# Two-layer graph network on one core: expert rows finished in their slots and read back; second layer's keys ahead of the pairs, query inversion in thirds

## The chip, the cores and the metric

One core of a Trainium2 chip runs the whole program. The metric is the device time of one execution in microseconds. The kernel before has a median of 1796.41 us in three runs (1795.48 to 1797.03).

## What is computed

`reference(x, src, dst, ...)` takes 3125 rows of 256 floats and 50000 edges sorted by destination, and applies two layers. Each layer adds two branches to the rows, and then the output of a mixture of experts:

```python
xn = _layernorm(x)
x = x + _L0_gnn_ref(xn, W_self, W_neigh, src, dst) + _L0_mix_ref(xn[None], ...)[0]
x = x + _L0_ffn_ref(_layernorm(x)[None], ...)[0]
xn = _layernorm(x)
x = x + _L1_gnn_ref(xn, edge_index, W, b) + _L1_mix_ref(xn[None], ...)[0]
x = x + _L1_ffn_ref(_layernorm(x)[None], ...)[0]
```

- First graph branch: the 32 largest of each row of `xn @ W_neigh` are kept, gathered by `src`, summed by `dst` and divided by the number of edges.
- First experts: 32 experts of hidden width 64. Each row goes to the expert with the largest logit; `relu(relu(row @ W1 + b1) @ W2 + b2)` is added to it.
- Second graph branch: with `deg` counting a loop of each node to itself, `agg = sum over edges and loops of xn[row] * dinv[row] * dinv[col]`, then `agg @ W.T + b`.
- Second mixing branch: linear attention. `q` and `k` go through `elu + 1`, `context = k^T v`, and `attn = (q @ context) * D_inv` with `D_inv = 1 / max(q . sum(k), 1e-6)`.

All is fp32.

## The kernel before

The 3125 rows lie in SBUF as `X`, 25 tiles of 128 rows, worked on in 5 chunks of 5 tiles. Each row of `X` has four more columns for its scale, its shift, a probability and its number (`C_RS`, `C_NM`, `C_PRB`, `C_ID`). The program is written out by hand for each engine; semaphores order the engines, and each engine and each DMA queue goes through its own list in order.

**Pairs.** Both layers sum messages by destination in the same way. POOL gathers the edges' source rows from a table in DRAM, 8 gathers of 128 rows to a group, 49 groups, into a ring of 7 groups (`fetch`, L504). A *pair* is a group with one tile of 128 destinations that occurs in it; there are 73 in a layer. For each pair DVE makes 8 one-hot tiles `oh` (L933), PE multiplies them with the group's rows (L1438, 16 matmul records for one pair), and DVE adds the sum of the pair before to `acc` (L937). The one-hot tiles have room for one pair, in two halves, so DVE is at most one pair ahead. The list of pairs is cut into segments; `segment(...)` on PE and on DVE runs the pairs of one stretch between other work of the layer, and both start it with register loads of where it begins and ends.

**First layer's experts.** Rows are normed, routed, and scattered by POOL into slots in DRAM, one block of 128 slots per expert and part of an expert, 56 blocks (L529). `turn` runs 8 blocks in two halves of 4: SP loads rows and expert weights (`load`, L392 and L395, 192.5 KB of weights for a block), PE transposes the rows (L1572), multiplies into the hidden layer (L1578) and the outputs (L1584), ACT copies (L768) and rectifies (L772), DVE rectifies the outputs (L1248) and SP stores them to `yslots` in DRAM (`store`, L400). SP loads the next turn's rows and weights when a turn's outputs are in PSUM. There are 7 turns.

**Way into the second layer.** POOL gathers each row's expert output back (L536, 25 gathers). `whole_rows(1)` on DVE adds it (L858) and takes mean and variance (L833, L836); ACT writes the row normed and scaled by `dinv` into `acc` (L665), which is both the table's row and the start of the row's sum; SP stores it to `table[1]` (L371). When all five chunks are stored, POOL begins the second layer's gathers.

**Second layer's pair stage.** First come five chunks of keys and values: PE transposes normed rows (L1321), runs one segment, multiplies keys and values (L1327), runs two segments, and multiplies keys by values (L1448). Between them ACT makes exponents and values (L675 to L679) and DVE the keys (`features`, L972) after the second segment, and `keys_values` adds to `KV` (L978). Then come five chunks of queries: PE multiplies the queries (L1420), runs a segment, multiplies the normaliser (L1420 again), runs a segment, waits for `b_q_scaled`, multiplies the result (L1520) and runs two segments; the last segment of the last chunk is long (15 groups). DVE clamps (L1103), inverts (L1104) and multiplies (L1107) 1280 columns at once, adds a bias row (L1110), and later adds the result to `X` (L1114):

```python
do(v.tensor_scalar(flat(ex), ps[:, 0:KD * CN], 1e-6, None, ALU.max))
do(v.reciprocal(flat(ex), flat(ex)))
for j in range(CT):
    q = slice(j * D, (j + 1) * D)
    i = v.tensor_tensor(QT[:, q], QT[:, q], flat(ex)[:, q], ALU.mult)
i.then_inc(S["b_q_scaled"], 1)
```

After the last pair, DVE adds the last sum (L1125) and frees the aggregation: transposes, weights, routing and the second experts, which the change leaves alone.

## Time and profile before

| | |
|---|---|
| median of three runs | 1796.41 us |
| profiled execution, its own time / its span | 1796.49 / 1794.7 us |
| busy: PE, DVE, POOL, ACT | 75%, 46%, 49%, 21% of the span |
| mean granted TensorE clock | 0.854 of full speed |
| 742 to 850 us: first layer's experts | PE 82, DVE 18, ACT 30, POOL 0 us busy; DMA share 0.75 |
| 850 to 900 us: way into the second layer | PE 0, DVE 24, ACT 18, POOL 25 us busy |
| 900 to 1097 us: pairs with keys and values | PE 146, DVE 47, ACT 38, POOL 149 us busy |
| 1097 to 1318 us: pairs with queries | PE 168, DVE 137, ACT 15, POOL 157 us busy |
| 1318 to 1428 us: last stretch of pairs | PE 108, DVE 63, POOL 69 us busy |

How to read the rows further down: a row of the timeline gives the start in us from the span's start, the time in us that the row covers, the engine, the line of the kernel, the operation with its output and input, how many instructions the row merges (xN), and in brackets the engine's idle time before it and what ended that. A row of the chain of waits gives start, us and what ran. SPq is the queue of DMA issues on SyncE. "issue" is time in which an engine waited for nothing that the profile shows, such as register loads.

### The profile page before, as it was taken

The numbers are of one execution on the slowest core, as the hardware profiler recorded it, in microseconds if no ns is written. First come the engines' busy times: TensorE is split into PE (matmuls) and PEld (weight loads), VectorE is DVE, ScalarE is ACT, GpSimd is POOL, SyncE is SP. The second block draws the span as 40 slices with busy tenths as digits, with TensorE's granted clock in tenths as the row PEclk, the third lists the DMA queues.
The fourth block names the chain that finished last, engine by engine and source line by source line (L and its number), as shares of the span: only waits on it lengthen the run. The fifth ranks groups of instructions, "written<-read, shape, count | busy, mean of one in ns | idle before, by whom it ended". The sixth has DMA issues, their size and how long they took to land.

```text
span 1794.7 us, 24470 instructions
## 1 busy us (share of the span) xinstructions
PE 1339.2 (75%) x5630; PEld 1043.3 (58%) x5631; DVE 828.4 (46%) x2765; ACT 377.5 (21%) x594; POOL 882.5 (49%) x922
## 2 busy tenths in 40 slices
PE   4778788878889954287067887777879983399996
PEld 3657567656667743176045555566667772176674
DVE  7974565555545575021412224665565443023314
ACT  3422222122210051032322120000000041224331
POOL 2137777777777601300577777776667302301011
PEclk8989899989999955587568898898889985699998
DMA  8523333333343300586434343343233102524320
GB/s 309 221 69 116 105 118 117 103 118 104 104 135 103 87 1 18 162 251 216 136 120 134 120 134 119 118 118 104 86 91 104 56 1 98 173 73 134 111 82 22
DMA packets 103888, 205.99 MB, mean 115 GB/s; under 512 B 18560, under 2 KB 66127, under 8 KB 102812
## 3 DMA queue, kind: packets, MB, share of 16 engines
q0 software_dynamic: 42768, 115.15, 21.6%
q1 hardware_dynamic: 61068, 90.26, 15.0%
q8 instruction: 19, 0.31, 0.1%
q14 instruction: 33, 0.27, 0.0%
HBM read 161.04 MB, written 45.86 MB: 115 GB/s over the span
## 4 chain that ended last, share of the span: by engine, by line
PE 61%; DVE 16%; issue 7%; ACT 4%; POOL 4%; DVEq 3%; SPq 2%; DMA 2%; POOLq 0%; ACTq 0%
PE ps L1438 26%; PE ps L1622 6%; PE ps L1611 6%; PE ps L1420 4%; PE ps L1327 2%; DVE TE L1104 2%; POOL slots L529 2%; DVE Wk L1002 2%; PE ps L1520 2%; PE ps L1554 2%; DVE m L999 2%; PE ps L1353 2%; PE ps L1321 2%; PE ps L1534 1%; POOL ring L536 1%
## 5 line engine op out<-in xcount | busy, mean ns | idle before, releaser
L504 POOL DMA_INDIRECT ring<-table,src x784 | 752.5, 960 | 271.4 <-issue 249.3
L1438 PE MATMUL ps<-ring,oh 128*128 x2336 | 583.4, 407 | 107.5 <-DVE oh L933 93.9
L1438 PEld LDWEIGHTS ps<-ring,oh 128*128 128x128 f32 x2336 | 466.1, 204 | 219.8 <-issue 149.0
L933 DVE TENSOR_SCALAR oh<-iota,dst 128x128 f32 x1168 | 258.9, 308 | 351.3 <-PE ps L1438 252.3
L546 POOL DMA_INDIRECT out_dram<-Wk,oidx x32 | 31.5, 985 | 209.9 <-DVEq L1275 188.4
L1622 PE MATMUL ps<-ring,acc 128*128 128x256 f32 (+1 forms) x512 | 112.7, 381 | 0.8 <-ACT acc L801 0.8
L1611 PE MATMUL ps<-xT,ring 128*128 128x489 f32 x256 | 108.7, 584 | 1.1 <-issue 1.1
L1622 PEld LDWEIGHTS ps<-ring,acc 128*128 128x128 f32 (+1 forms) x512 | 94.4, 186 | 17.2 <-ACT acc L801 1.5
L1321 PE MATMUL ps<-ident,XN 128*128 128x128 f32 x200 | 35.9, 346 | 91.1 <-ACT XN L592 58.7
L1257 DVE TENSOR_TENSOR Wk<-ps,lng 128x768 f32<-128x768 f32 x7 | 6.7, 958 | 192.7 <-PE ps L1622 192.7
L1321 PEld LDWEIGHTS ps<-ident,XN 128*128 128x128 f32 x200 | 32.1, 187 | 92.1 <-issue 66.3
L536 POOL DMA_INDIRECT ring<-yslots,gidx x25 | 25.5, 1019 | 119.6 <-DMA yslots<-TE 112.3
L1611 PEld LDWEIGHTS ps<-xT,ring 128*128 128x128 f32 x256 | 49.6, 194 | 56.0 <-issue 55.5
L529 POOL DMA_INDIRECT slots<-X,sidx x25 | 24.6, 986 | 106.9 <-DVEq L1241 99.5
L529 POOL DMA_INDIRECT slots<-acc,sidx x25 | 25.6, 1024 | 96.6 <-DVEq L1224 89.2
L801 ACT ACTIVATE acc<-ps,b 128x489 f32<-128x489 f32 x64 | 42.8, 668 | 141.1 <-PE ps L1611 140.9
L1520 PE MATMUL ps<-wm,Kb 128*128 128x256 f32 x100 | 33.6, 512 | 46.3 <-DVE Kb L1107 46.3
L1248 DVE TENSOR_SCALAR Wk<-ps 128x1024 f32<-128x1024 f32 x7 | 8.6, 1225 | 116.0 <-PE ps L1584 116.0
L1572 PE MATMUL ps<-ident,ring 128*128 128x128 f32 x64 | 13.2, 373 | 64.2 <-DMA ring<-ew_dram 59.0
L937 DVE TENSOR_TENSOR acc<-acc,ps x146 | 61.0, 417 | 0.2
L1520 PEld LDWEIGHTS ps<-wm,Kb 128*128 128x128 f32 x100 | 26.4, 270 | 53.6 <-issue 48.2
L1572 PEld LDWEIGHTS ps<-ident,ring 128*128 128x128 f32 x64 | 10.4, 193 | 67.0 <-issue 67.0
(301 smaller groups left out, 1754.6 us busy)
## 6 DMA issues: line engine op xcount, KB each, us to landing
ring<-w_dram SPq DMA_DIRECT2D x16, 1024.0 KB, 7.2
ring<-table,src POOLq DMA_INDIRECT x784, 2.8
slots<-acc SPq DMA_DIRECT2D x4, 1792.0 KB, 8.2
xT<-xnT_d SPq DMA_DIRECT2D x10, 640.0 KB, 4.6
ring<-ew_dram SPq DMA_DIRECT2D x32, 192.5 KB, 2.7
acc<-ew_dram SPq DMA_DIRECT2D x24, 192.5 KB, 2.7
xnT_d<-xT SPq DMA_DIRECT2D x7, 640.0 KB, 3.9
slots<-acc SPq DMA_DIRECT2D x4, 1040.0 KB, 10.7
```

Of the source, the lines that this page charges most:

```text
L504: gp.indirect_dma_start(ring4[:, g % R, j, 0:D], None, table[L], bass.IndirectOffsetOnAxis(ap=src[:, t:t + 1], axis=0)).then_inc(slot_in[g ...
L529: gp.indirect_dma_start(slots[L], bass.IndirectOffsetOnAxis(ap=sidx[:, t:t + 1], axis=0), XALL[:, t, :] if L == 0 else X[:, t, :], None, b ...
L536: gp.indirect_dma_start(YB[:, t, :], None, yslots, bass.IndirectOffsetOnAxis(ap=gidx[:, t:t + 1], axis=0)).then_inc(back[t // CT], 16)
L801: ac.activation(h1[:, m, :], ps[:, (2 + m % 4) * B:(2 + m % 4) * B + CAP], ACT.Relu, bias=b11[:, e * MT + m:e * MT + m + 1]).then_inc(S["f ...
L933: i = v.tensor_scalar(oh[:, j, :], iota[:, bass.ds(w128, P)], dst[:, bass.ds(g4 + j, 1)], None, ALU.is_equal)
L937: v.tensor_tensor(r, r, ps[:, bass.ds(((n + n0 + 1) % 2) * B + 6 * B, AP_)], ALU.add).then_inc(S["added"], 1)
L1321: i = tp(ps[:, at + k * CN + j * P:at + k * CN + (j + 1) * P], srcb[:, j, k * P:(k + 1) * P], ident[:])
L1420: i = mm(ps[:, m * CN + a0:m * CN + a1], stationary(q, m), moving(q)[:, a0:a1], start=q == k(m)[0], stop=q == k(m)[-1])
L1438: i = mm(ps[:, bass.ds(((n + n0) % 2) * B + 6 * B, AP_)], oh[:, j, :], ring[:, bass.ds((g % R) * (GT * AP_) + j * AP_, AP_)], start=j == 0 ...
L1520: i = mm(o_, QT[:, q * CN + j * P:q * CN + (j + 1) * P], Mx[:, q, :], start=q == 0, stop=q == 1)
L1611: i = mm(ps[:, (2 + m % 4) * B:(2 + m % 4) * B + CAP], w11[:, s, k, m * P:(m + 1) * P], xb1T[:, k, 0:CAP], start=k == 0, stop=k == KD - 1)
L1622: i = mm(ps[0:rws, at:at + D], h1[:, m, t * P:t * P + rws], w21[:, s, m, :], start=m == 0, stop=m == MT - 1)
```

## The change

1. **Experts finish their rows.** `X` itself, with its four columns, is scattered to the slots (so slots have 260 columns), and `dinv` is computed before that and lies in the column `C_PRB`. In a turn ACT norms the slots' rows (`slot_rows`) before PE transposes them. DVE then finishes the row: `grown` rectifies the output, adds the row, takes mean and variance; `sent` makes the scale and writes the row normed and multiplied by `dinv` beside it. POOL scatters both, 512 columns a row, to `both` in DRAM by row number. The gather back, the table store and `yslots` are gone. SP's loads are written out turn by turn, rows two turns ahead, weights one.
2. **Read back.** SP reads `X` and then the running sums `acc` from `both`. The second layer's gathers read the left halves of the rows of `both` (`src` is doubled). `returned_rows` takes the chunks' statistics.
3. **Outputs read first.** DVE takes `grown` of both halves of a turn before `sent` of both. PE transposes the first half into other banks and waits for the outputs' reader only at the second half.
4. **Keys and values ahead of pairs.** PE multiplies chunk 0's keys and values before its first pair, and those of chunk c + 1 after the last segment of chunk c. DVE's `features` moves ahead of the second segment.
5. **Inversion in thirds.** Three stretches of 427, 427 and 426 columns with a segment between; PE's three segments lie ahead of its wait for `b_q_scaled`.

```diff
@@ SP
+                        sp.dma_start(X[:, c * CT:c * CT + n, 0:D], both[c * CN:c * CN + n * P, D:2 * D].rearrange("(j p) f -> p j f", p=P)).then_inc(x_in[c], 16)
...
+                        sp.dma_start(a3[:, c * CT:c * CT + n, 0:D], both[c * CN:c * CN + n * P, 0:D].rearrange("(j p) f -> p j f", p=P)).then_inc(S["sums_begun"], 16)
...
+                    load_rows(0)
+                    load_experts(0)
+                    load_rows(1)
+                    load_experts(1)
+                    for q in range(TURNS - 2):
+                        sp.wait_ge(S["e_rows"], 2 * q)
+                        load_rows(q + 2)
+                        sp.wait_ge(S["e_y_in_psum"], 2 * q + 3)
+                        load_experts(q + 2)
@@ POOL
-                    for h in range(2):
-                        gp.wait_ge(e_put[h], 16 * (NB0 // TURN0) + 16)
-                    for t in range(NT):
-                        gp.indirect_dma_start(YB[:, t, :], None, yslots, bass.IndirectOffsetOnAxis(ap=gidx[:, t:t + 1], axis=0)).then_inc(back[t // CT], 16)
+                    gp.tensor_tensor(src[:], src[:], src[:], ALU.add).then_inc(S["src_doubled"], 1)
+                    for u in range(2 * TURNS):
+                        gp.wait_ge(S["e_rows"], u + 1)
+                        for k in range(Q0):
+                            gp.indirect_dma_start(both, bass.IndirectOffsetOnAxis(ap=eidx[:, u % 4, k:k + 1], axis=0), both0[u % 4][:, k, :], None,
+                                                  bounds_check=N - 1, oob_is_err=False).then_inc(e_sent[u % 4], 16)
@@ ACT
+                    def slot_rows(q, h):
+                        ac.wait_ge(ex_in[q % 3][h], 16 * (q // 3 + 1))
+                        if q:
+                            ac.wait_ge(S["e_rows_transposed"], 2 * q + h - 1)
+                        b = xb0(q, h)
+                        for k in range(Q0):
+                            i = ac.activation(xn0[h][:, k, :], b[:, k, 0:D], ACT.Identity, scale=b[:, k, C_RS:C_RS + 1], bias=b[:, k, C_NM:C_NM + 1])
+                        i.then_inc(S["e_normed"], 1)
@@ DVE
+                    v.wait_ge(S["sums_begun"], 16 * (NC + 1))
                     n0 = v.snap(v.value_load(bi_row[0:1, NG - 1:NG], min_val=NG, max_val=MAXN))
...
                         segment(L, c * KPARTS, n0, 0, 1)
+                        features(c, False)
                         segment(L, c * KPARTS, n0, 1, 2)
-                        features(c, False)
                         segment(L, c * KPARTS, n0, 2, 3)
                         keys_values(c)
...
+                        thirds = (0, 427, 854, KD * CN)
+                        def inverse(k):
+                            q = slice(thirds[k], thirds[k + 1])
+                            do(v.tensor_scalar(flat(ex)[:, q], ps[:, q], 1e-6, None, ALU.max))
+                            do(v.reciprocal(flat(ex)[:, q], flat(ex)[:, q]))
+                            return v.tensor_tensor(QT[:, q], QT[:, q], flat(ex)[:, q], ALU.mult)
...
+                        inverse(0)
+                        segment(L, c * parts + at0, n0, 2, 3)
+                        inverse(1)
+                        segment(L, c * parts + at0, n0, 3, 4)
+                        inverse(2).then_inc(S["b_q_scaled"], 1)
...
+                    def grown(u):
+                        q, h = u // 2, u % 2
+                        if u >= 4:
+                            v.wait_ge(e_sent[u % 4], 16 * Q0 * (u // 4))
+                        v.wait_ge(S["e_y_in_psum"], u + 2)
+                        y = ps[:, (6, 0)[h] * B:(6, 0)[h] * B + Q0 * D].rearrange("p (s f) -> p s f", f=D)
+                        do(v.scalar_tensor_tensor(both0[u % 4][:, :, D:2 * D], y, 0.0, xb0(q, h)[:, :, 0:D], ALU.max, ALU.add))
+                        v.sem_inc(S["e_y_written"], 1)
+                        for k in range(Q0):
+                            i = v.bn_stats(st0[:, h, k, :], both0[u % 4][:, k, D:2 * D])
+                        do(i)
...
+                    def sent(u):
...
+                        v.wait_ge(S["e_sd"], u + 1)
+                        do(v.reciprocal(sc0[:, h, 1, :], sc0[:, h, 0, :]))
...
+                        for k in range(Q0):
+                            i = v.tensor_scalar(both0[u % 4][:, k, 0:D], both0[u % 4][:, k, D:2 * D], sc0[:, h, 1, k:k + 1], sc0[:, h, 2, k:k + 1], ALU.mult, ALU.add)
+                        i.then_inc(S["e_rows"], 1)
+
+                    for q in range(TURNS):
+                        grown(2 * q)
+                        grown(2 * q + 1)
+                        sent(2 * q)
+                        sent(2 * q + 1)
@@ PE
+                    rows_turned(0)
+                    products(0)
+                    with pe.Fori(0, NC - 1) as c:
+                        segment(L, c * KPARTS, n0, 0, 1)
+                        segment(L, c * KPARTS, n0, 1, 2)
+                        outer_product(c)
+                        rows_turned(c + 1)
+                        segment(L, c * KPARTS, n0, 2, 3)
+                        products(c + 1)
...
-                        segment(L, c * parts + at0, n0, 1, 2)
+                        segment(L, c * parts + at0, n0, 1, 4)
                         held("b_q_scaled", c + 2)
```

On POOL, between the scatter to the slots and the second layer's gathers, the program of before has:

```order
L529 DMA slots<-acc,sidx 7168x256 x25
L536 DMA ring<-yslots,gidx 128x256 x25
L479 TENSOR_LOAD bi_row
L479 ISA x2
L504 DMA ring<-table,src 128x256 x56
```

and the changed one (`both` is the DRAM array of finished rows, `eidx` the row numbers):

```order
L556 DMA both<-ring,eidx 3125x512 x12
L556 DMA both<-acc,eidx 3125x512 x4
L556 DMA both<-ring,eidx 3125x512 x8
L501 TENSOR_LOAD bi_row
L501 ISA x2
L526 DMA ring<-both,src 128x256 x56
```

The 25 gathers behind the last turn are gone; 56 scatters of 512 columns stand within the turns, the last ones ahead of the gathers.

On SP, behind the last expert load or store and ahead of the stores of transposed rows, the program of before has:

```order
L400 DMA yslots<-Wk 128x4x256
L400 DMA yslots<-TE 128x4x256
L371 DMA table<-acc 128x5x256 x5
L372 UNCONDITIONAL_BRANCH
L372 ISA
L329 ISA
L329 DMA xnT_d<-xT 256x1x640
```

and the changed one:

```order
L419 DMA ring<-ew_dram 128x385
L389 DMA X<-both 128x5x256 x4
L389 DMA X<-both 128x4x256
L390 DMA X<-both 53x256
L394 DMA acc<-both 128x5x256 x4
L394 DMA acc<-both 128x4x256
L395 DMA acc<-both 53x256
L396 UNCONDITIONAL_BRANCH
L396 ISA
L345 ISA
L345 DMA xnT_d<-xT 256x1x640
```

Stores of outputs and of the table went, and twelve loads from `both` came.

On DVE, in a query chunk of the second layer, the program of before has, after the second segment's pairs:

```order
L1103 TENSOR_SCALAR TE<-ps 128x1280
L83 ISA
L1104 RECIPROCAL TE<-TE 128x1280
L83 REGISTER_ALU
L1107 TENSOR_TENSOR Kb<-Kb,TE 128x256 x5
```

and the changed one, with what follows the first third:

```order
L1146 TENSOR_SCALAR TE<-ps 128x427
L84 ISA
L1147 RECIPROCAL TE<-TE 128x427
L84 REGISTER_ALU
L1148 TENSOR_TENSOR Kb<-Kb,TE 128x427
L965 ISA
L965 TENSOR_LOAD seg_row
L965 ISA x2
L967 UNCONDITIONAL_BRANCH
L967 ISA
L968 TENSOR_LOAD pair_row
```

The next segment's register loads now come after a third of the inversion, and its one-hot tiles after them.

## Rows read from the trace of the kernel before

**Rows 1.** The page, its head.

```profile
span 1794.7 us, 24470 instructions
```

**Rows 2.** Timeline, the experts' first turn and the last turn's first outputs.

```profile
743.69 4.19 SPq L395 DMA_DIRECT2D ring<-ew_dram  x4
...
760.37 2.05 PE L1578 MATMUL ps<-Kb,ring 128*64 128x128 f32 x16
...
764.50 1.23 DVE L1248 TENSOR_SCALAR Wk<-ps 128x1024 f32<-128x1024 f32 x1 [51.83 <-PE ps L1584]
...
846.39 1.23 DVE L1248 TENSOR_SCALAR Wk<-ps 128x1024 f32<-128x1024 f32 x1 [11.92 <-PE ps L1584]
```

**Rows 3.** Windows: us, busy PE, PEld, DVE, ACT, POOL, clock, DMA share, GB/s.

```profile
783.60:797.20 13.60, 11.83 (x62) 10.59 (x61) 2.45 (x2) 3.26 (x9) 0.00 (x0) 0.75 0.89 280
...
912.00:940.00 28.00, 22.67 (x62) 15.06 (x63) 6.01 (x21) 4.33 (x7) 21.30 (x23) 0.80 0.37 107
```

**Rows 4.** Timeline, from the experts' last store to the first pair.

```profile
853.19 0.99 POOL L536 DMA_INDIRECT ring<-yslots,gidx  x1 [112.26 <-DMA yslots<-TE]
...
900.52 0.94 POOL L504 DMA_INDIRECT ring<-table,src  x1 [14.54 <-issue]
...
912.67 6.18 PE L1438 MATMUL ps<-ring,oh 128*128 x16 [10.29 <-POOLq L513]
```

**Rows 5.** Timeline of PE, second chunk of keys and values.

```profile
949.62 6.48 PE L1438 MATMUL ps<-ring,oh 128*128 x16 [4.05 <-DVE oh L933]
955.93 8.74 PE L1327 MATMUL ps<-wqkv,xT 128*128 128x512 f32 x20
964.51 3.64 PE L1438 MATMUL ps<-ring,oh 128*128 x16
972.70 5.19 PE L1438 MATMUL ps<-ring,oh 128*128 x16 [4.55 <-DVE oh L933]
...
985.28 5.42 PE L1438 MATMUL ps<-ring,oh 128*128 x16 [4.06 <-DVE oh L933]
```

**Rows 6.** Timeline, DVE and PE in one query chunk.

```profile
1205.40 8.15 DVE L1104 RECIPROCAL TE<-TE 128x1280 f32<-128x1280 f32 x1 [0.15 <-DVE TE L1103]
1213.70 1.77 DVE L1107 TENSOR_TENSOR Kb<-Kb,TE 128x256 f32<-128x256 f32 x5
...
1215.77 7.36 PE L1520 MATMUL ps<-wm,Kb 128*128 128x256 f32 x20 [9.71 <-DVE Kb L1107]
...
1219.30 1.71 DVE L933 TENSOR_SCALAR oh<-iota,dst 128x128 f32 x8 [2.16 <-issue]
```

**Rows 7.** Chain of waits: first and last query chunk, last stretch of pairs.

```profile
1280.53 4.32 PE ps L1420 x16
...
1318.53 1.52 PE ps L1438 x7
```

**Rows 8.** Timeline of PE, first query chunk and the aggregation's first transposes.

```profile
1099.62 7.40 PE L1420 MATMUL ps<-xT,wqkv 128*128 128x512 f32 x16 [0.98 <-ACT wm L696]
...
1428.19 1.31 PE L1321 MATMUL ps<-ident,acc 128*128 128x128 f32 x10 [1.11 <-DVEq L1127]
```

**Rows 9.** Timeline, operations like those of a changed turn.

```profile
773.22 1.12 ACT L772 ACTIVATE Hs<-ps,acc 64x128 f32<-64x128 f32 x4 [0.87 <-PE ps L1578]
...
774.78 3.72 PE L1584 MATMUL ps<-acc,Hs 65*128 65x256 f32 x16
...
780.27 1.15 PE L1572 MATMUL ps<-ident,ring 128*128 128x128 f32 x8 [1.77 <-DVE TE L1248]
...
861.13 1.49 DVE L858 TENSOR_TENSOR X<-X,ring 128x1280 f32<-128x1280 f32 x1 [11.29 <-DMA ring<-yslots,gidx]
...
862.02 1.42 POOL L536 DMA_INDIRECT ring<-yslots,gidx  x1 [0.30 <-issue]
862.66 1.73 DVE L833 BATCH_NORM_STATS2 st<-X 128x6 f32<-128x256 f32 x5
...
893.33 2.56 ACT L665 ACTIVATE acc<-X,nm,rs 128x256 f32<-128x256 f32 x5 [0.85 <-DVE nm L864]
```

More of the change, by code:

```diff
@@ L45 @@
 STAIL = CAP - (ST - 1) * P
+TURNS = NB0 // TURN0
 MT = F1 // P
@@ L97, in build @@
         xnT_d = dr("xnT_d", [P, KD, NP])
-        table = [dr("table0", [NP, D]), dr("table1", [NP, D])]
-        slots = [dr("slots0", [NB0 * P, D]), dr("slots1", [XB1, XW])]
-        yslots = dr("yslots0", [NB0 * P, D])
+        table0 = dr("table0", [NP, D])
+        both = dr("both", [N, 2 * D])
+        table = [table0, both.rearrange("n (a f) -> (n a) f", a=2)]
+        slots = [dr("slots0", [NB0 * P, XW]), dr("slots1", [XB1, XW])]
         X = sb("X", [P, NT, XW])
@@ L279, in build @@
         x_in = [ctx.enter_context(nc.semaphore(f"x_in{c}")) for c in range(NC)]
-        back = [ctx.enter_context(nc.semaphore(f"back{c}")) for c in range(NC)]
         table_put = [ctx.enter_context(nc.semaphore(f"table_put{h}")) for h in range(2)]
@@ L397, in store @@
-                    def store(q):
-                        for h in range(2):
-                            held("e_y_written", q * 2 + (h + 2))
-                            sp.dma_start(yslots[bass.ds(q * (TURN0 * P) + h * (Q0 * P), Q0 * P), :].rearrange("(s p) f -> p s f", p=P),
-                                         y0[h].rearrange("p (s f) -> p s f", s=Q0)).then_inc(e_put[h], 16)
-                    load(0, 0)
-                    with sp.Fori(0, NB0 // TURN0 // 2) as i:
-                        for p in range(2):
-                            q = i * 2 + p
-                            held("e_y_in_psum", q * 2 + 1)
-                            load(q + 1, 1 - p)
-                            store(q)
@@ L755, in _ @@
                     agg_turned(0)
+                else:
+                    ac.wait_ge(S["deg_ready"], 1)
+                    ac.activation(sdeg[:], deg[:], ACT.Sqrt, bias=ones[:, 0:1]).then_inc(S["deg_sd"], 1)
                 root(2 * L + 1, 0)
@@ L773, in turn @@
                             i.then_inc(S["e_hidden_written"], 1)
-                    with ac.Fori(0, NB0 // TURN0 // 2) as i2:
-                        for p in range(2):
-                            turn(i2 * 2 + p, p)
-                    turn(NB0 // TURN0 - 1, 0)
+                        if q + 1 < TURNS:
+                            for h in range(2):
+                                slot_rows(q + 1, h)
+                    for h in range(2):
+                        slot_root(2 * TURNS - 2 + h)
@@ L868, in whole_rows, with returned_rows, spread2, scales2 @@
                         v.sem_inc(S["x_scales_ready"], 1)
+            def returned_rows():
+                def spread2(c):
+                    v.wait_ge(x_in[c], 64 if c == NC - 1 else 32)
+                    for j in range(CT):
+                        i = v.bn_stats(st2[:, c % 2, j, :], rows(c, j))
+                    do(i)
+                    for j in range(CT):
+                        i = v.bn_aggr(mv2[:, c % 2, j, :], st2[:, c % 2, j, :])
+                    i.then_inc(S["stat"], 1)
+                def scales2(c):
+                    v.wait_ge(S["stat_sd"], 2 * NC + c + 1)
+                    q = slice(c * CT, (c + 1) * CT)
+                    do(v.reciprocal(rs[:, q], sd2[:, c % 2, :]))
+                    v.scalar_tensor_tensor(nm[:, q], mv2[:, c % 2, :, 0], -1.0, rs[:, q], ALU.mult, ALU.mult).then_inc(S["stat_rs"], 1)
+                spread2(0)
+                for c in range(1, NC):
+                    spread2(c)
+                    scales2(c - 1)
+                scales2(NC - 1)
             v.wait_ge(S["start_set"], 2)
-            whole_rows(0)
+            whole_rows()
             v.memset(KV[:], 0.0).then_inc(S["a_kv_cleared"], 1)
@@ L1178, in _ @@
                 whole(1)
+                if L == 0:
+                    v.wait_ge(S["deg_sd"], 1)
+                    v.wait_ge(S["ids_placed"], 2)
+                    do(v.reciprocal(dinv, sdeg[:]))
                 for c in range(NC):
@@ L1563, in _ @@
                 if L == 0:
-                    def turn(q, p, full):
+                    for q in range(TURNS):
+                        p = q % 2
                         for h in range(2):
-                            if h == 0:
-                                held("e_y_written", q * 2 + 1)
-                            pe.wait_ge(e_in[p][h], full)
-                            pe.sem_inc(S["idle_t"], 1)
-                            for s in range(Q0):
+                            if h == 1:
+                                pe.wait_ge(S["e_y_written"], q * 2 + 1)
+                            pe.wait_ge(S["e_normed"], q * 2 + (h + 1))
+                            for k2 in range(Q0):
@@ L1586, in turn @@
+                            for k2 in range(Q0):
+                                i = mm(ps[:, (6, 0)[h] * B + k2 * D:(6, 0)[h] * B + (k2 + 1) * D], h0[0:F0 + 1, h, k2 * P:(k2 + 1) * P],
+                                       wb0(p, h)[0:F0 + 1, k2, KD * F0:KD * F0 + D], start=True, stop=True)
                             i.then_inc(S["e_y_in_psum"], 1)
-                    per = 16 * (Q0 + 1)
-                    with pe.Fori(0, NB0 // TURN0 // 2) as i2:
-                        for p in range(2):
-                            turn(i2 * 2 + p, p, (i2 + 1) * per)
@@ L1592, in _ @@
-                    turn(NB0 // TURN0 - 1, 0, (NB0 // TURN0 // 2 + 1) * per)
                 else:
```

223 lines of the change are left out of this document (112 added, 111 removed).

## The prediction

> **What bounds the kernel now.** I read the page first, then the timeline around the end of the first layer's experts, then the timeline of PE, DVE and POOL in the second layer's pair stage, and last the chain of waits there. The profiled execution spans 1794.7 us [rows 1]; its own time is 1796.5 us, against a median of 1796.4 us of the runs shown, so the sum below can be set against either.
>
> The expert stage runs seven turns. The DVE row on the first half's outputs stands at 764.50 in the first turn and at 846.39 in the last [rows 2]: 81.9 us for six turns, 13.65 us each. In [rows 3] the DMA engines are 0.89 busy there at 280 GB/s, which makes 315 GB/s at full share. After the last outputs the way back is serial: store, wait, 25 gathers (POOL waited 112.26 us for this store), add, norm, table store; POOL's first gather of the second layer starts at 900.52 and PE's first pair at 912.67 [rows 4]. So 66.3 us pass from 846.39 to the first pair, most of it with PE idle.
>
> In the pair stage POOL gathers from 900.52 on, but PE and DVE, by turns, set the end. Per chunk of keys and values PE idles twice, 4.05 and 4.55 us, for one-hot tiles that DVE makes only after another job, and the pair behind such a gap takes 6.48 or 5.19 us where one in steady work takes 3.64 [rows 5]. One chunk is 35.7 us long (949.62 to 985.28). In the query chunks the reciprocal of 8.15 us stops DVE and PE waits 9.71 us for its product [rows 6]. Four such chunks last from 1099.62 to 1280.53, 45.2 us each, and the last stretch of pairs begins at 1318.53 [rows 7, 8]. The aggregation's transposes start at 1428.19, 1.11 us after the last pair [rows 8].
>
> **The change part by part.**
>
> *First turn.* SP now issues both row loads, then eight weight loads. Rows come first, so normalising and transposing lie beside the weight loads (4.19 us for four issues [rows 2]). The first half's weights should be there at about 750.5 (742.3, two row issues of 0.65, four weight issues of 4.2, some 2.7 to land) and the second half's near 755, against 760.37 when PE starts on the second half now. I take 4.4 us: the first outputs at 760.1 instead of 764.5. Bounds: 0 and 6.
>
> *Six turns.* Each engine's load per turn, with the durations of [rows 9]: DVE does per half one pass over 1024 elements (1.2, from 1.49 for 1280), four statistics and four aggregates (1.7 by four fifths of 1.73 and some 0.4), and about six short ones and four passes of 256 (2.4): 5.5, so 11 us a turn. ACT: eight norm passes (2.56 for five, so 4.1), two copies, eight rectified tiles (1.12 for four) and two roots: 9. POOL: eight scatters at 0.95 to 1.0 plus 0.30 of issue: 10 to 10.4. SP: eight weight issues of 1.05 and two others: 9.7; its stores are gone. PE: transposes 1.15 per half, hidden 2.05, outputs 3.72 for both: 10.1. DMA: 1.58 MB of weights, 1.06 MB of rows, 446 valid rows of 2 KB: 3.55 MB, at 315 GB/s 11.3 us. The chain through one turn is: first outputs, DVE on both halves until the second is read (4.6), transposes 1.15, copy 1.1, hidden 2.05, then the first outputs again (1.9): 11.6 with the waits between. Nothing is above 12, much is near it: I take **12.2 us**, between 11.6 (that chain) and 16 (all of it in each other's way). Gain 6 x 1.45 = 8.7. The last turn's outputs then stand at 833.3.
>
> A scatter's price is the doubtful one, since POOL and DVE did not run together here before. In [rows 9] one gather took 1.42 us, the one that overlapped DVE's addition of two SBUF tiles; its neighbours take 0.95 to 0.99 [rows 4]. Were all eight like it, POOL would need 13.8 us a turn, 9.6 us more in all. The Trainium skill, "GPSIMD Engine Reference", section "Specifications", says that GpSimd shares its SBUF interface with VectorE and that an instruction with two SBUF inputs contends; the added large passes have one SBUF input, so by that rule 0.95 stands and the sum stays as it is. The row of 1.42 agrees with it.
>
> *From the last outputs to the first pair.* From 833.3: DVE is through both halves' statistics at +6.6 and scales them until +9.0 and +11.4; POOL sends eight tiles from +9.0 on, the last lands near +21.5. Gone are the store, the 25 gathers, the additions and the table store. POOL's gathers may start at +22 (855, 45 us sooner). But new is that X and the running sums come back from DRAM: 12 loads, 6.4 MB, beside gathers that take 0.37 of the DMA engines at 107 GB/s [rows 3]. The rest of 0.63 is 198 GB/s: 32 us, to +55.5. DVE waits for the sums before it makes the first one-hot tile; clearing, register loads (2.16 of issue in [rows 6]) and four tiles bring the first pair to about +61, against 66.3 now. **Gain 5.4**, and by then chunk 0's keys and values are done as well. Bounds of the reload: 20 us (all 315 GB/s) and 60 us (no more than the gathers' own 107).
>
> *Keys and values ahead of the pairs.* The gap of 4.05 and the slow pair behind it (6.48 - 3.64 = 2.8) go at four chunk borders: 27 us. The products of chunk 0 (8.7 [rows 5]) are done in the idle time before: 8.7. The other gap stays: after one pair DVE still waits for ACT's values. Chunk 0's gap shrinks by some 3, and I take 3 off for what was hidden: **36**; bounds 8.7 and 39.
>
> *Inversion in thirds.* A third costs 8.15/3 + 1.49/3 + 1.77/3 and two gaps, 4.1 us; the register loads that follow (2.16 of issue) overlap only a little, and a first half of tiles is 0.9: PE, which has some 2.3 us of its pair left, idles about 4 us behind each of the first two thirds and 1.8 behind the last. That is 9.8 in place of 9.71, and it puts two pairs per chunk behind a gap instead of one long product (7.36 [rows 6], half of 8.74 at full clock). So about nothing in four chunks; in the fifth the product moves behind the last pairs. Together **2.6**; bounds -8 and +14. What the pairs show is told by their time: after 4.05 us idle PE's 16 matmuls took 6.48 us, in steady work 3.64 [rows 5]. The Trainium skill, "TensorE: Matmul & The Clock Gate", part 1, says that the array runs at half rate until it has been kept busy; it speaks against cutting one long gap into two short ones, and the trace agrees. Without that loss the sum would be 14 us lower.
>
> *The new end.* The last chunk's third third, product and addition now lie behind the last pair: inversion until +1.8, product 4.4, addition 1.5, DVE's register loads and last sum 2.6, where now 1.11 passes [rows 8]. **+10** with transposes at the lower clock; bounds 5 and 13.
>
> Sum: -4.4 - 8.7 - 5.4 - 36 - 2.6 + 10 = **-47.1**, so 1749.4. The pairs would end near 1369; the gathers, from 855 on, near 1350, so the earlier gathers are worth nothing beyond the first pair. The removed copies on ACT in routing (it waits for PE there) and 0.1 MB more to clear cost or give nothing.
>
> **The rivals.**
> 1. *Turns in each other's way.* 16 us a turn: 1772. For it: DMA at 0.89 already. Against: no engine above 12.
> 2. *The reload.* At 107 GB/s it takes 60 us: 1777. For it: two streams on the same engines. Against: 0.63 of them is free.
> 3. *Phase of keys and values keeps its gaps*, only the 8.7 goes: 1777. For it: one gap is kept anyway.
> 4. *The gathers set the end.* 855, 392 gathers at 0.95 + 0.30, and some 12 for the last group: 1357 instead of 1369, 1738.
> 5. *Slower: the scatter's price goes with its bytes.* A row is now 2 KB. With c us for a scatter a turn lasts 8(c + 0.3), and the way out 8(c - 0.95) more. At 1.9 (twice the row) the time is 1790; at c = 2.05 the gain is used up; at 2.6 it is 1828. Against: 25 scatters or gathers of 1 KB cost 0.95 whichever way. The Trainium skill, "DMA: Bandwidth & Descriptors", section "Anatomy of one DMA", says that many descriptors go out before generating them costs more; no row here has 2 KB, so the trace does not show it.
>
> **How the numbers follow.** The forecast has 0.54, rival 1 0.13, rival 2 0.12, rival 3 0.06, rival 4 0.06, rival 5 0.04 at about 1790 and 0.05 above 1796. Low end: short turns (-3.6), reload at full rate (-12), the cheaper ends of the last three terms (-14): 1720. High end: rivals 1 to 3, with a little on top: 1782. A measurement of this kernel tells 0.2% (3.6 us) from no change. Faster: 0.54 + 0.13 + 0.12 + 0.06 + 0.06, and what of rival 5 stays under 1793: 0.93. Same 0.02, slower 0.05.
>
> **What would show it.** Right: turns of 11.6 to 13 us, scatters of about 1 us, the first gather 21 to 23 us after the last turn's first outputs, the first pair some 61 after them and behind the reload, one gap instead of two per key chunk, two gaps of about 4 us per query chunk, 10 us between the last pair and the first aggregation transpose. Wrong: a turn over 14, a scatter over 1.5, a reload over 45 us, or POOL's gathers still running when PE waits for them at the end.

## The result and the profile after

The change takes 1744.38 us (median of 4 runs, 1743.75 to 1745.49) against 1796.72 us for the kernel before (4 runs): a ratio of 0.971, with an interval of 0.970 to 0.973. That is 52.3 us less; 47.1 was forecast, and 1744.38 lies 5 us below the 1749.4 of the sum. The profiled execution spans 1742.0 us against 1794.7 [rows 1]. Between marks that both traces have, the 52.7 us come from here:

| each stretch from the mark above, up to | before | after | difference | forecast |
|---|---|---|---|---|
| first outputs of the experts | 764.50 | 760.77 | -3.7 | -4.4 |
| last turn's first outputs | 81.89 | 71.78 | -10.1 | -8.7 |
| first pair | 66.28 | 59.09 | -7.2 | -5.4 |
| first query product | 186.95 | 149.08 | -37.9 | -36 |
| fifth chunk's query product | 180.75 | 181.77 | +1.0 | about 0 |
| end of the last pair | 146.71 | 139.37 | -7.3 | -2.6 |
| aggregation's first transposes | 1.11 | 9.59 | +8.5 | +10 |
| end | 366.51 | 370.55 | +4.0 | 0 |

The timeline of the change, experts' first and last turn on DVE, then POOL behind the last turn (as in [rows 2, 4]):

```profile
760.77 1.23 DVE L1300 SCALAR_TENSOR_TENSOR ring<-ps,ring 128x1024 f32<-128x1024 f32 x1 [46.53 <-PE ps L1677]
...
832.55 1.22 DVE L1300 SCALAR_TENSOR_TENSOR ring<-ps,ring 128x1024 f32<-128x1024 f32 x1 [0.55 <-PE ps L1677]
...
842.05 0.98 POOL L556 DMA_INDIRECT both<-ring,eidx  x1 [1.19 <-issue]
...
854.73 1.00 POOL L526 DMA_INDIRECT ring<-both,src  x1 [2.71 <-issue]
```

Six turns take 71.78 us, 11.96 each (12.2 forecast). A scatter of 128 rows of 2 KB takes 0.98 us, as the scatters of 1 KB in the kernel before do (L529, median 0.98), so the price that the slower rival needed isn't there. The gathers start 22.2 us behind the last turn's first outputs (22 forecast).

The windows of the change show two of the turns and the read back (columns as in [rows 3]):

```profile
760.77:771.88 11.11, 9.26 (x65) 8.21 (x64) 9.92 (x37) 8.48 (x21) 1.74 (x2) 1.00 0.87 266
771.88:784.59 12.71, 10.87 (x66) 9.64 (x65) 10.00 (x37) 8.56 (x22) 9.06 (x10) 0.87 0.95 303
...
855.00:887.00 32.00, 12.81 (x30) 6.36 (x30) 12.56 (x61) 10.14 (x19) 24.37 (x26) 0.63 0.97 318
```

Turns are 11.1 to 11.2 us where PE's granted clock is 1.00 (2.4 GHz), and 12.7 to 12.8 where it is 0.87, by estimate a quarter of the turn at the lower level, 1.2 GHz; three of the six are long. In none of the six does PE wait for anything but DVE's reading of the second outputs, 1.84 to 1.92 us a turn, as here:

```profile
801.80 1.09 PE L1664 MATMUL ps<-ident,xT 128*128 128x128 f32 x8 [1.92 <-DVEq L1301]
```

In the read back the DMA engines are 0.97 busy.

DVE and PE of the change, timeline at the first pair and in the second chunk of keys and values (as in [rows 5]):

```profile
886.54 0.91 DVE L1076 MEMSET ps<- 128x1024 f32 x1 [13.78 <-DMA acc<-both]
...
891.64 9.19 PE L1513 MATMUL ps<-ring,oh 128*128 x32 [5.92 <-DVE oh L975]
...
916.55 3.64 PE L1513 MATMUL ps<-ring,oh 128*128 x16
924.81 6.16 PE L1513 MATMUL ps<-ring,oh 128*128 x16 [4.61 <-DVE oh L975]
930.80 2.39 PE L1523 MATMUL ps<-Vb,Kb 128*128 128x129 f32 x20
```

DVE stops waiting for the sums 54.0 us behind the last turn's first outputs (55.5 forecast). One gap of 4.5 to 4.6 us per chunk is left where two were.

PE in one query chunk of the change, behind the first two thirds and at the product:

```profile
1198.48 9.34 PE L1513 MATMUL ps<-ring,oh 128*128 x32 [4.87 <-DVE oh L975]
1212.74 5.42 PE L1513 MATMUL ps<-ring,oh 128*128 x16 [4.92 <-DVE oh L975]
1218.10 4.55 PE L1610 MATMUL ps<-wm,Kb 128*128 128x256 f32 x20
```

PE idles twice and the product runs at once and at the higher clock; in two of the four chunks a shorter gap of 2.2 us stands ahead of the product as well.

POOL's last gather in the change, and PE from the last stretch of pairs on (as in [rows 7, 8]):

```profile
1349.23 0.95 POOL L526 DMA_INDIRECT ring<-both,src  x1 [0.30 <-issue]
...
1271.55 90.31 PE L1513 MATMUL ps<-ring,oh 128*128 x384 [0.17 <-issue]
1364.02 4.56 PE L1610 MATMUL ps<-wm,Kb 128*128 128x256 f32 x20 [2.17 <-DVE Kb L1148]
1371.45 1.31 PE L1396 MATMUL ps<-ident,acc 128*128 128x128 f32 x10 [2.87 <-DVEq L1173]
1374.09 7.63 PE L1625 MATMUL ps<-wn,Kb 128*128 128x256 f32 x20 [1.33 <-ACT Kb L748]
```

Two things ask for an explanation. The last stretch of the table is 4 us longer, in work that the change leaves alone: its first product takes 7.63 us. And the gathers end at 1350.2, only 11.7 us ahead of the last pair's end, with two pairs still to do for the last group. So the runs ask two questions: what do the thirds cost in all, and what sets the end of the pairs now?

### The profile page after: what moved, and what is told of

Read it like the earlier page. It is cut to its first block, busy times and chain, and to the rows that moved or that the text cites. A ratio compares the mean times of both kernels' runs of the same rounds, so it can differ in the third digit from the quotient of the medians.

```text
span 1742.0 us, 24562 instructions
## 1 busy us (share of the span) xinstructions
PE 1329.4 (76%) x5630; PEld 1031.1 (59%) x5631; DVE 875.9 (50%) x2998; ACT 388.4 (22%) x634; POOL 915.0 (53%) x954
## 4 chain that ended last, share of the span: by engine, by line
PE 35%; DVE 6%; issue 3%; DVEq 2%; ACT 2%; DMA 1%; POOL 1%; SPq 1%; POOLq 0%; ACTq 0%
PE ps L1513 12%; PE ps L1709 6%; PE ps L1698 6%; DVE TE L1147 2%; PE ps L1495 2%; PE ps L1402 2%; PE ps L1625 2%; PE ps L1610 1%; PE ps L1396 1%; POOL slots L548 1%; DVE oh L975 1%; SPq L394 1%; DMA acc<-both 1%; PE ps L1523 1%; DVE X L1192 1%
## 5 line engine op out<-in xcount | busy, mean ns | idle before, releaser
L1513 PE MATMUL ps<-ring,oh 128*128 x2336 | 589.4, 410 | 124.6 <-DVE oh L975 117.8
L526 POOL DMA_INDIRECT ring<-table,src x392 | 378.7, 966 | 118.5 <-issue 117.0
L526 POOL DMA_INDIRECT ring<-both,src x392 | 376.3, 960 | 121.9 <-issue 121.3
L548 POOL DMA_INDIRECT slots<-X,sidx x50 | 50.2, 1003 | 213.7 <-DVEq L1290 110.0
L1698 PEld LDWEIGHTS ps<-xT,ring 128*128 128x128 f32 x256 | 49.6, 194 | 56.0 <-issue 55.5
L556 POOL DMA_INDIRECT both<-ring,eidx x44 | 43.1, 980 | 50.6 <-DVE ring L1319 35.2
L1402 PE MATMUL ps<-wqkv,xT 128*128 128x512 f32 x100 | 45.4, 611 | 8.4 <-ACT xT L593 8.4
L712 ACT ACTIVATE TE<-ps 128x1280 f32<-128x1280 f32 x10 | 12.4, 1237 | 176.3 <-PE ps L1495 176.2
L1495 PE MATMUL ps<-xT,wqkv 128*128 128x512 f32 (+3 forms) x160 | 47.5, 452 | 2.1 <-DVE KV L1026 1.1
L1664 PE MATMUL ps<-ident,Wk 128*128 128x128 f32 x56 | 8.2, 295 | 51.2 <-ACT Wk L781 51.2
L723 ACT ACT_TABLE_LOAD x10 | 12.8, 1283 | 141.7 <-DVE rt L1114 141.7
```

The costliest lines, as they stand in the source:

```text
L526: gp.indirect_dma_start(ring4[:, g % R, j, 0:D], None, table[L], bass.IndirectOffsetOnAxis(ap=src[:, t:t + 1], axis=0)).then_inc(slot_in[g ...
L548: gp.indirect_dma_start(slots[L], bass.IndirectOffsetOnAxis(ap=sidx[:, t:t + 1], axis=0), X[:, t, :], None, bounds_check=slots[L].shape[0] ...
L556: gp.indirect_dma_start(both, bass.IndirectOffsetOnAxis(ap=eidx[:, u % 4, k:k + 1], axis=0), both0[u % 4][:, k, :], None, bounds_check=N - ...
L1402: i = mm(ps[:, j * B:(j + 1) * B], xT[:, k, j * P:(j + 1) * P], wqkv[:, k, D:3 * D], start=k == 0, stop=k == KD - 1)
L1495: i = mm(ps[:, m * CN + a0:m * CN + a1], stationary(q, m), moving(q)[:, a0:a1], start=q == k(m)[0], stop=q == k(m)[-1])
L1513: i = mm(ps[:, bass.ds(((n + n0) % 2) * B + 6 * B, AP_)], oh[:, j, :], ring[:, bass.ds((g % R) * (GT * AP_) + j * AP_, AP_)], start=j == 0 ...
```

## The experiments

Ratios are to the kernel before, timed on the same chip as each run; the change has 0.971 (0.970 to 0.973). Differences in us are between medians of three chips (the change, runs 1 to 4, runs 5 to 8), on which the kernel before takes 1796.7, 1794.8 and 1794.7 us, so about 2 us of a difference to the change can come from the chip.

**1. Whole inversion** (part 5 alone undone).

```diff
-                        inverse(0)
-                        segment(L, c * parts + at0, n0, 2, 3)
-                        inverse(1)
-                        segment(L, c * parts + at0, n0, 3, 4)
-                        inverse(2).then_inc(S["b_q_scaled"], 1)
+                        do(v.tensor_scalar(flat(ex), ps[:, 0:KD * CN], 1e-6, None, ALU.max))
+                        do(v.reciprocal(flat(ex), flat(ex)))
...
+                        segment(L, c * parts + at0, n0, 2, 3)
...
+                        segment(L, c * parts + at0, n0, 3, 4)
@@ PE
-                        segment(L, c * parts + at0, n0, 1, 4)
+                        segment(L, c * parts + at0, n0, 1, 2)
...
-                    if L == 0:
-                        segment(L, c * parts + at0, n0, 5, 7)
+                    segment(L, c * parts + at0, n0, (5, 2)[L], (7, 4)[L])
```

> Part 5 alone undone: one inversion of 1280 columns, the product ahead of the last two segments, as before the change. Theory A (the thirds cost time): the four query chunks last 45.2 us each as they do with thirds, the fifth chunk takes its product back inside (pairs end near 1368 instead of 1361.9), the aggregation's transposes follow 1.1 us behind the last pair instead of 9.6, and the stretch from there to the end shrinks from 370.6 to 366.5 us because PE arrives at full clock. Total 1738, 6 us faster than the change. Theory B (the thirds pay their way, and the longer end stretch has another cause in the first layer's edits): the end stretch stays at 370 us and the total is 1744 to 1748.

Measured: 1738.50 us, ratio 0.969 (0.967 to 0.972). That is 5.9 us less by the medians and 3.8 by the ratios; the four single times spread over 10 us and the interval overlaps that of the change, so the times alone don't settle it. The trace, which is of the fastest of the four, says more, since it tells the stretch from the first query product to the end apart from the rest. PE of this run:

```profile
1037.44 6.25 PE L1490 MATMUL ps<-xT,wqkv 128*128 128x512 f32 x16 [0.98 <-ACT wm L706]
...
1107.74 7.00 PE L1605 MATMUL ps<-wm,Kb 128*128 128x256 f32 x20 [8.69 <-DVE Kb L1148]
...
1218.38 4.48 PE L1490 MATMUL ps<-xT,wqkv 128*128 128x512 f32 x16
...
1262.70 101.50 PE L1508 MATMUL ps<-ring,oh 128*128 x432 [0.16 <-issue]
1365.31 1.31 PE L1391 MATMUL ps<-ident,acc 128*128 128x128 f32 x10 [1.11 <-DVEq L1168]
1367.95 4.58 PE L1619 MATMUL ps<-wn,Kb 128*128 128x256 f32 x20 [1.33 <-ACT Kb L748]
```

Four query chunks take 180.9 us (1037.44 to 1218.38), against 181.8 in thirds: one long gap or several short ones come to nearly the same. From the first query product to the end this run needs 693.0 us (its span is 1730.4), the change 701.3 (1040.72 to 1742.0): in these two traces the thirds cost 8.3 us. 1.11 us pass behind the last pair instead of 9.59, and the rest lasts 365.1 us instead of 370.6. The other traces agree: with thirds (the change, runs 2, 3 and 5) 9.6 to 11.6 us pass and the rest lasts 369.8 to 370.6; without them (before, runs 1, 4, 6, 7 and 8) 1.1 pass and the rest lasts 365.0 to 366.5. Theory A holds.

Why the rest is longer with thirds, the windows of the change and of this run show, both over the aggregation's first two chunks:

```profile
1371.45:1397.59 26.14, 17.89 (x60) 13.90 (x60) 6.63 (x22) 5.11 (x8) 0.00 (x0) 0.74 0.00 1
```

```profile
1365.31:1387.22 21.91, 14.02 (x61) 11.14 (x61) 6.64 (x22) 5.11 (x8) 0.00 (x0) 0.84 0.00 0
```

The same work takes 26.1 us at a granted clock of 0.74 and 21.9 at 0.84. With thirds PE idles 2.17 and 2.87 us around the late product before it gets there, and its first product runs at the lower clock (7.63 us against 4.58).

**2. Keys and values behind the first segment** (part 4 alone undone).

```diff
@@ DVE
                         segment(L, c * KPARTS, n0, 0, 1)
+                        segment(L, c * KPARTS, n0, 1, 2)
                         features(c, False)
-                        segment(L, c * KPARTS, n0, 1, 2)
                         segment(L, c * KPARTS, n0, 2, 3)
@@ PE
-                    rows_turned(0)
-                    products(0)
-                    with pe.Fori(0, NC - 1) as c:
+                    with pe.Fori(0, NC) as c:
+                        rows_turned(c)
                         segment(L, c * KPARTS, n0, 0, 1)
+                        products(c)
                         segment(L, c * KPARTS, n0, 1, 2)
-                        outer_product(c)
-                        rows_turned(c + 1)
                         segment(L, c * KPARTS, n0, 2, 3)
-                        products(c + 1)
...
+                        outer_product(c)
```

> Part 4 alone undone: in each key chunk PE takes a segment, then keys and values, then two segments and the outer product; DVE makes the keys after the second segment. Theory A (the steps of the sum add up, the gain of part 4 is its own): 38 us slower than the change, 1782, with two gaps of about 4 us per key chunk back and some 187 us from the first pair to the first query product instead of 149. Theory B (much of the gain comes from gathers that start 45 us sooner and fill the ring before the first pair): 5 to 20 us slower only, 1750 to 1765.

Measured: 1778.12 us, 0.990 (0.987 to 0.993), 33.7 us over the change. POOL's first gather and PE of this run:

```profile
856.69 1.00 POOL L526 DMA_INDIRECT ring<-both,src  x1 [2.70 <-issue]
...
893.58 6.23 PE L1513 MATMUL ps<-ring,oh 128*128 x16 [24.74 <-DVE oh L975]
...
1079.23 6.41 PE L1495 MATMUL ps<-xT,wqkv 128*128 128x512 f32 x16 [0.98 <-ACT wm L706]
```

From the first pair to the first query product pass 185.7 us, against 149.1. Its gathers start within 2 us of the change's (854.73), and the loss is nearly the full one all the same: theory A.

**3. Keys after the second segment** (one line of DVE moved against the change).

```diff
                         segment(L, c * KPARTS, n0, 0, 1)
-                        features(c, False)
                         segment(L, c * KPARTS, n0, 1, 2)
+                        features(c, False)
                         segment(L, c * KPARTS, n0, 2, 3)
```

> One line moved against the change: DVE makes a chunk's keys after the second segment's one-hot tiles instead of ahead of them; PE's order stays. The gap of 4.6 us per key chunk should go, and the slow pair behind it. Theory A (the gathers now set the end: the last one ends at 1350.2, its group lands 2.1 us later and has two pairs of 3.7 us, so no last pair can end before 1359.8, and it ends at 1361.9 now): the queries begin 25 to 35 us sooner, but the total falls by 0 to 3 us only, 1741 to 1744, and PE waits for POOL's landings in the last stretch. Theory B (PE and DVE still set the end): 25 to 35 us faster, 1710 to 1720.

Measured: 1745.53 us, 0.973 (0.971 to 0.975): no gain. PE of this run, with the first query product and the last pairs:

```profile
914.09 7.30 PE L1513 MATMUL ps<-ring,oh 128*128 x32
921.23 2.39 PE L1523 MATMUL ps<-Vb,Kb 128*128 128x129 f32 x20
...
995.28 5.42 PE L1513 MATMUL ps<-ring,oh 128*128 x16 [3.55 <-POOLq L535]
...
1020.22 6.13 PE L1495 MATMUL ps<-xT,wqkv 128*128 128x512 f32 x16 [0.98 <-ACT wm L706]
...
1300.57 10.22 PE L1513 MATMUL ps<-ring,oh 128*128 x32 [3.24 <-POOLq L535]
...
1351.95 10.13 PE L1513 MATMUL ps<-ring,oh 128*128 x32 [3.69 <-POOLq L535]
1364.56 6.24 PE L1610 MATMUL ps<-wm,Kb 128*128 128x256 f32 x20 [2.48 <-DVE Kb L1148]
1373.67 1.31 PE L1396 MATMUL ps<-ident,acc 128*128 128x128 f32 x10 [2.87 <-DVEq L1173]
```

The two pairs run without a gap (7.30 us for 32 matmuls) and the queries begin 20.5 us sooner (2.9 of them gained before the first pair), short of the 25 to 35 expected: from the fifth chunk of keys on (995.28) PE waits for POOL's gathers to land. It does so again until the last pair ends at 1362.1, where it ended at 1361.9 in the change. The gathers set the end of the pairs. That end is 13.5 us behind the last gather's (1348.6), since the last two pairs run partly at the lower clock behind their wait (10.13 us; 7.38 in run 4).

**4. Both edits** (whole inversion, keys after the second segment: the diffs of runs 1 and 3).

> The edits of the two runs before together: whole inversion with its product ahead of the last segments, keys after the second segment. Theory A (gathers bound the last pair at 1359.8 and the thirds cost their tail): the aggregation's transposes start near 1361 instead of 1371.5, the rest lasts 366.5 us, total 1730. Theory B (PE and DVE set the end): the two gains add, 1705 to 1715. If the thirds cost nothing, no better than the run with the line moved alone.

Measured: 1732.46 us, 0.965 (0.963 to 0.968). That is clear of the change and, at 13.1 us less, of run 3, from which it differs by the inversion alone. Its first and last pairs are those of run 3, with PE waiting for POOL; PE of this run:

```profile
1353.95 7.38 PE L1508 MATMUL ps<-ring,oh 128*128 x32 [2.04 <-POOLq L535]
1362.44 1.31 PE L1391 MATMUL ps<-ident,acc 128*128 128x128 f32 x10 [1.11 <-DVEq L1168]
1365.08 4.58 PE L1619 MATMUL ps<-wn,Kb 128*128 128x256 f32 x20 [1.33 <-ACT Kb L748]
```

Once the gathers fix the last pair, a product moved behind it saves nothing ahead of it, so the whole of its price shows: 1.1 us pass instead of 11.6, and the rest is 366.2 us instead of 369.8. Theory A. The gains don't add: one by one the edits give 5.9 and -1.2 us, together 11.9.

**5. Outputs read in turn** (part 3's order alone undone on DVE, against the change).

```diff
                         grown(2 * q)
-                        grown(2 * q + 1)
                         sent(2 * q)
+                        grown(2 * q + 1)
                         sent(2 * q + 1)
```

> Part 3's order alone undone on DVE, against the change: in each turn the first half's rows are scaled and written before the second half's outputs are read. Theory A (the chain through a turn sets its length: PE's second transposes wait for the reader of the second outputs): the reading comes 2.3 to 2.7 us later, the six turns last 14.3 instead of 12.0 us, the last turn's first half goes out 3 us sooner, and because the gathers bound the pairs the total grows by 9 to 12 us, 1754 to 1756. Theory B (DVE's and POOL's load sets the turn, not the order): turns stay at 12 us, 1742 to 1745.

Measured: 1769.02 us, 0.986 (0.984 to 0.987): 24.6 us slower, twice what theory A said. Windows and PE's timeline of this run, second turn:

```profile
776.46:793.03 16.57, 11.58 (x66) 10.34 (x65) 10.09 (x37) 8.55 (x22) 8.18 (x10) 0.79 0.87 274
```

```profile
784.02 1.97 PE L1664 MATMUL ps<-ident,xT 128*128 128x128 f32 x8 [4.99 <-DVEq L1301]
785.92 3.32 PE L1671 MATMUL ps<-XN,ring 128*64 128x128 f32 x16
```

PE waits 4.99 us for the reader of the second outputs where the change waits 1.9, 3.1 us a turn, a little more than was priced. What was left out is that the clock then falls in every turn (mean granted clock 0.79 to 0.80; transposes 1.97 us, against 1.09 in a short turn of the change). Six turns take 100.2 us, 16.7 each. The order of two blocks on DVE is worth 28 us in the turns, more than the turns gained against the kernel before (81.9 us): without it, part 1 would have cost time there.

**6. First sums read back first** (on top of run 4).

```diff
+                        if c == 1:
+                            sums(0, "sums_first")
...
-                    v.wait_ge(S["sums_begun"], 16 * (NC + 1))
+                    v.wait_ge(S["sums_first"], 16)
...
                         segment(L, c * KPARTS, n0, 2, 3)
+                        v.wait_ge(S["sums_begun"], 16 * NC)
                         keys_values(c)
```

> On top of the run with whole inversion and later keys (1732.5): the first chunk's sums are read back right behind the first chunk's rows, DVE waits for them alone before the first pair, and for the rest only behind the first chunk's pairs. Theory A (the gathers set the end of the pairs): the first pair starts 10 to 18 us sooner, near 875, the context too, and the total stays at 1731 to 1734. Theory B (the wait for the reload is on the path): 10 to 15 us faster, 1718 to 1722.

Measured: 1732.79 us, 0.965 (0.964 to 0.966), run 4's time. But the edit did not do what it was to do. DVE and PE of this run:

```profile
881.75 1.69 DVE L979 TENSOR_SCALAR oh<-iota,dst 128x128 f32 x8 [2.91 <-issue]
...
879.68 11.71 PE L1402 MATMUL ps<-wqkv,xT 128*128 128x512 f32 x20 [8.64 <-ACT xT L597]
891.22 7.38 PE L1513 MATMUL ps<-ring,oh 128*128 x32
```

ACT of this run, the square root for the fifth chunk and the copy of the first chunk's transposed rows:

```profile
876.45 0.30 ACT L673 ACTIVATE sd<-mv,eps 128x5 f32<-128x5 f32 x1 [4.36 <-DVE mv L901]
...
878.17 1.22 ACT L597 ACTIVATE xT<-ps 128x1280 f32<-128x1280 f32 x1
```

The first one-hot tiles start at 881.75, 8.6 us sooner than in the change, but PE is busy with the first chunk's keys and values until 891.2. ACT's copy for these stands behind the fifth chunk's root, and DVE gets that chunk's rows 4.4 us later than in the change (874.20 instead of 869.79). The first pair stays where it was, so the run doesn't tell the two theories apart.

**7. Last turn's order** (on top of run 4).

```diff
                         grown(2 * q)
+                        if q == TURNS - 1:
+                            sent(2 * q)
                         grown(2 * q + 1)
-                        sent(2 * q)
+                        if q < TURNS - 1:
+                            sent(2 * q)
```

> On top of the run with whole inversion and later keys (1732.5): in the last turn alone, where no later turn waits, DVE scales and hands over the first half before it reads the second half's outputs, so POOL's last eight scatters start about 3 us sooner. Theory A (the gathers, which start behind the scatters, set the end of the pairs): everything from the first gather on comes 3 us sooner, 1729 to 1730. Theory B (PE and DVE set it): no change, 1732 to 1733.

Measured: 1731.36 us, 0.965 (0.964 to 0.966), 1.1 us below run 4 where 3 were expected; the intervals overlap. From the last turn's first outputs to the first gather pass 19.8 us (832.89 to 852.73), 2.2 less than in run 4's trace (833.07 to 855.11), but the six turns of this profile took 73.4 us with four long ones. By the times, whether it gains stays open. What the traces do show is that the first gather carries the end with it: from its start to the aggregation's first transposes pass 507.3 us in run 4, 508.2 in run 6 and 508.6 here.

**8. Filler** (on top of run 7): PE multiplies in its idle time.

```diff
                             if h == 1:
+                                if q:
+                                    for k2 in range(12):
+                                        at = 5 * B + (k2 % 4) * P
+                                        tp(ps[:, at:at + P], xn0[0][:, k2 % 4, 0:P], ident[:])
                                 pe.wait_ge(S["e_y_written"], q * 2 + 1)
```

> On top of the run with the last turn's order: PE fills its idle 1.9 us of a turn, ahead of the wait for the reader of the second outputs, with 12 transposes into a bank of PSUM that is free then and is written again before it is read; the results don't change. Turns last 11.1 to 11.2 us where PE's granted clock is 1.0 and 12.7 to 12.8 us where it is 0.87; three of six are long. Theory A (the clock falls because of PE's idle time in the turn): all turns last 11.1 to 11.4 us, the gathers start 4 to 6 us sooner, 1723 to 1726. Theory B (the clock falls for another reason, or the filler delays the chain): turns no shorter, 1729 to 1735.

Measured: 1729.31 us, 0.964 (0.962 to 0.965), the fastest of all; against run 7 the intervals overlap, and the time lies in theory B's range, not in A's. The traces tell more. Windows of run 7 (first, a long turn) and of this run:

```profile
783.34:796.11 12.77, 10.85 (x66) 9.63 (x65) 10.20 (x36) 8.49 (x21) 8.80 (x10) 0.87 0.99 349
```

```profile
772.23:783.41 11.18, 10.65 (x78) 9.58 (x77) 10.00 (x37) 8.55 (x22) 7.84 (x9) 1.00 0.94 289
783.41:796.33 12.92, 10.78 (x78) 9.48 (x77) 10.00 (x36) 8.58 (x22) 9.06 (x10) 1.00 0.99 349
```

And PE's timeline of this run, in the long turn:

```profile
792.33 1.96 PE L1672 MATMUL ps<-Kb,acc 128*64 128x128 f32 x16 [1.53 <-DMA acc<-ew_dram]
```

All six turns are granted 1.00, where run 7 has four at 0.87: the clock fell because of PE's idle time, as theory A says. Six turns last 69.3 us instead of 73.4, and from the first gather to the aggregation pass 507.2 us again. One is still long, for another reason: PE waits 1.53 us for weights while the DMA engines are 0.99 busy. The Trainium skill, "TensorE: Matmul & The Clock Gate", part 1, says that the array has to be kept busy to stay at full rate; the windows agree.

Most of the 4.1 us saved in the turns doesn't reach the end in these traces, and POOL of this run shows where part of it goes:

```profile
839.12 0.98 POOL L556 DMA_INDIRECT both<-ring,eidx  x1 [0.30 <-issue]
...
851.85 1.00 POOL L526 DMA_INDIRECT ring<-both,src  x1 [2.71 <-issue]
```

POOL's first gather starts 0.9 us sooner than in run 7 (852.73), where 4 to 6 were expected. The turns start 1.7 us later in this trace, which the filler doesn't explain. And POOL's last 16 scatters follow one another from 828.71 on, with the 0.3 us of issue between two and no other wait: it starts on the last turn's first rows at 839.12, 3.1 us after DVE has them ready. Eight scatters of 0.98 us and 0.30 of issue are 10.3 us of a turn of 11.2, so POOL is the next limit of a shorter turn.

## Why the prediction was right, and where its sum was off

- **First turn, turns, way out**: right within 2 us each. No computing engine stands above 10.9 us in a turn; the DMA engines, 0.87 to 1.00 busy in the first five, are nearer their limit, but PE waits for DVE alone. The chain over DVE's reading sets the turn, as worked out. The chain was taken at one clock; with PE at 1.00 it is 11.1 us, below the lower bound of 11.6, and at 0.87 12.8. Run 5, the same work in another order, shows that the chain rules, not the load of DVE and POOL.
- **Scatters** (rival 5): 0.98 us for 2 KB rows, beside DVE's large passes, each with one SBUF input. Twice the bytes at the same number of rows cost nothing on POOL. The Trainium skill, "DMA: Bandwidth & Descriptors", section "Anatomy of one DMA", says that many descriptors go out before generating them costs more; the 0.98 us agrees with it.
- **Reload** (rival 2): 33 us from SP's first issue (853.17) to DVE's release (886.54), 32 in the sum; the DMA engines were 0.97 busy, so their free share was nearly used up.
- **Keys and values**: -37.9 in the trace, 36 in the sum; run 2 takes 33.7 us back by the medians, 36.6 in the stretch itself.
- **Thirds and new end**: forecast +7.4 together (-2.6 and +10). The trace gives -6.3 (+1.0 and -7.3) and +8.5, then +4.0: +6.2 in all, and run 1 gives 8.3. The sign and the size were right, and two terms that nearly cancel were off. That four chunks come to "about nothing" is luck, for the terms given don't come to it: idle time of 9.8 us for 9.71, two pairs slower by 2.8 each and a product faster by 3.0 make +2.7 a chunk, 11 in four. The traces come to +1.0 in four by other sizes: 34.9 us idle against 38.5, pairs slower by 12.5 in all and not 22, products faster by 7.9 and not 12. The fifth chunk gave more, since a product and its gap left it; and the step that said nothing of the work behind the transposes missed what a PE that arrives at the lower clock costs there.
- **Rival 4** (the gathers): the end of the gathers was right (1350, measured 1350.2); the pairs end at 1361.9 where the sum had 1369, so the margin was far smaller than the 12 us that it was taken for. Rival 4 itself had the gathers' end at 1345 (392 at 1.25 us from 855), 5 us ahead of the 1350 that the sum used. In the change POOL decides nothing yet: in run 4, where it does set the end, the last pair ends 10.7 us behind the last gather (10.6 to 10.8 in runs 6 to 8), which in the change would be 1360.9. So the change has used up all but 1 us of what a faster PE or DVE could give in the pairs (runs 3, 4). A chance of 0.06 was low for a case this near.
- **The low end**: the cheaper ends of the last three terms are 3, 11.4 and 5 us, 19.4 together and not 14, so it should have read 1714.

The best version here, run 8, is 15 us faster than the change by the medians (14 by the ratios); some 12 of these (11) are the thirds taken back and the keys moved one segment on.

## What to carry to other kernels

Price a piece of work moved behind the last of a loop at its full length, and add what the next stage pays for an engine that arrives after idling; moved into a loop's own gaps it may give nothing at all. Before speeding up two engines of a stage, work out when the third could be done at the earliest: here the gathers' own end plus one group left 1 us for everything else. And where two engines hand a buffer back and forth, do first what the other waits for.

## What was not expected of the hardware

PE's granted clock doesn't fall evenly in a stage with a regular gap of 1.9 us in 11: of the change's six like turns three ran at 1.00 and three at 0.87, at a price of 1.6 us each; in the seven traces that share this order and have no filler it is two to four of six, which alone moves the end of the turns by some 3 us from trace to trace. With 1.5 us of work without use in each gap it was 1.00 in all six (run 8). With a gap of 5 us (run 5) it was 0.79 to 0.80 in every turn. What decides which of the like turns are long stays open.
